# State-space step with its output kept channel by channel: column tiles for pairs of heads, gate and norm in the same layout

## The diff under test

A step's output now has channels on partitions. The inner product takes the scaled x of a head as weights (64 columns) and the decay matrix as the moving operand (128 columns); the two heads of a pair write to partitions 0 to 63 and 64 to 127 of one bank. The carried term is made in the same layout by four products with parts of the state as weights. The gate product has its operands exchanged, with four gate products for each sequence kept in sg. The output is gated without the norm's factor, split, and projected; the factor (reciprocal root of the mean square, per token) is applied when the projection is added to the sum. Squares are made by ScalarE, added in two halvings by GpSimd, and summed over partitions by a TensorE product with a column of 1/512. The decay per token is loaded from HBM as a broadcast (exc), made in the step phase in place of one row of par. The skip term x * D is made by ScalarE from cv, not by GpSimd. xs, dtx, xw, xd and bt have one buffer in place of two, and the last chunk of a sequence makes no xs, bt and xw. PLAN has the convolutions in other steps, with two of them for the sequence after the next begun one step earlier. The order on all engines is changed accordingly.

```diff
+            for j in range(4):
+                act.wait_ge(run, j + 1)
+                act.activation(exc[:, 4 * j:4 * j + 4, :].rearrange("h a t -> h (a t)"), pc[2 + j % 2][0:HEADS, :], ACT.Exp).then_inc(ex, 1)
...
-PLAN = [([("x", 0)], [("x", 1)]), ([("x", 2), ("g", 3)], [("x", 3)]), ([("x", 4), ("x", 5)], [("g", 4)]),
-        ([("g", 5)], [("g", 6)]), ([("g", 7), ("x", 0)], [("x", 1)]), ([("x", 2), ("x", 3)], [("x", 4)]),
-        ([("x", 5)], [("g", 0)]), ([("g", 1)], [("g", 2)])]
+PLAN = [([("g", 2), ("g", 3)], [("x", 2)]), ([("x", 3), ("g", 4)], [("x", 4)]), ([("x", 5)], [("g", 5)]),
+        ([("x", 0), ("g", 6)], [("x", 1)]), ([("g", 7)], [("x", 2)]), ([("x", 3)], [("x", 4)]),
+        ([("x", 5)], [("g", 0)]), ([("x", 0), ("g", 1)], [("x", 1)])]
+PLAN_FIRST = ([("x", 0), ("g", 3)], [("x", 1), ("x", 2)])
...
-        sg = sb("sg", [P, 4, 512])
+        sg = sb("sg", [P, 2, KD, SEQ])
         dab = sb("dab", [P, 2, HPG * P])
         dec = sb("dec", [P, 2, HPG * P])
         eye8 = sb("eye8", [P, HPG, P])
-        xs, dtx, xw, xd = (sb(n, [P, 2, 512]) for n in ("xs", "dtx", "xw", "xd"))
-        bt = sb("bt", [P, 2, P])
+        xs, dtx, xw, xd = (sb(n, [P, 512]) for n in ("xs", "dtx", "xw", "xd"))
+        exc = sb("exc", [P, 2, KD, P])
+        bt = sb("bt", [P, P])
         state = sb("state", [P, 512])
-        t1 = sb("t1", [P, 512])
-        y = sb("y", [P, 2, 512])
-        junk = sb("junk", [P, 512])
+        y = sb("y", [P, 2, KD * P])
+        yy = sb("yy", [P, KD * P])
         yt = sb("yt", [P, 2, KD * P], F32R)
-        ss = sb("ss", [P, 2])
+        mean = sb("mean", [P, 1])
...
+            def load_exc(hf, g, s):
+                for f in range(2):
+                    sp.dma_start(exc[f * HD:(f + 1) * HD, s % 2, :, :],
+                                 exc_dram.rearrange("(m f) t -> f m t", f=2)[f][bass.ds(g * KD, KD), bass.ds(hf * HT + s * P, P)]
+                                 .partition_broadcast(HD)).then_inc(exc_ld[s % 2], 16)
...
-            def x_parts(u, it, s):
-                b, c, r = s // 4, s % 4, s % 2
+            def x_parts(u, q, it, s):
+                b, c = s // 4, s % 4
                 if c == 0:
                     pool.wait_ge(par_ld[b], 32 * it + 32)
-                pool.wait_ge(xs_done, u + 2)
-                pool.tensor_tensor(heads(xw[:, r, :]), heads(xs[:, r, :]), bc(par[:, b, c, WDT_, :], HD), ALU.mult).then_inc(xw_done, 1)
-                pool.tensor_tensor(heads(xd[:, r, :]), heads(xs[:, r, :]), bc(dpar[:, b, :], HD), ALU.mult).then_inc(xd_done, 1)
+                if c < 3:
+                    pool.wait_ge(xs_done, 3 * q + c + 2)
+                    pool.wait_ge(b_done, 3 * q + c + 1)
+                    pool.tensor_tensor(heads(xw[:]), heads(xs[:]), bc(par[:, b, c, WDT_, :], HD), ALU.mult).then_inc(xw_done, 1)
+            def square_sum(u):
+                pool.wait_ge(sq_done, u + 2)
+                pool.tensor_tensor(yy[:, 0:2 * P], yy[:, 0:2 * P], yy[:, 2 * P:4 * P], ALU.add).then_inc(pair_done, 1)
+                pool.wait_ge(pair_done, u + 2)
+                pool.tensor_tensor(yy[:, 0:P], yy[:, 0:P], yy[:, P:2 * P], ALU.add).then_inc(sum_done, 1)
+            def scale_rows(v, r):
+                pool.wait_ge(ve_done, v + 2)
+                pool.tensor_tensor(rs[:, r:r + 1], ve[:, r:r + 1], half[:], ALU.pow).then_inc(rs_done, 1)
...
-            def x_and_m(u, it, s):
-                b, c, r = s // 4, s % 4, s % 2
-                dve.wait_ge(xs_done, u + 2)
+            def scaled(u, q, it, s):
+                b, c = s // 4, s % 4
+                if c < 3:
+                    dve.wait_ge(xs_done, 3 * q + c + 2)
+                else:
+                    dve.wait_ge(a_done, u + 2)
                 if c == 0:
                     dve.wait_ge(par_ld[b], 32 * it + 32)
-                dve.tensor_tensor(heads(dtx[:, r, :]), heads(p_turn[:]), bc(par[:, b, c, DT_, :], HD), ALU.mult).then_inc(dtx_done, 1)
-                dve.wait_ge(bt_done, u + 2)
+                dve.tensor_tensor(heads(dtx[:]), heads(p_turn[:]), bc(par[:, b, c, DT_, :], HD), ALU.mult).then_inc(dtx_done, 1)
+            def masked(u, q, s):
+                c, r = s % 4, s % 2
+                if c < 3:
+                    dve.wait_ge(bt_done, 3 * q + c + 2)
+                else:
+                    dve.wait_ge(a_done, u + 2)
                 dve.wait_ge(scan_done, u + 2)
                 d = dec[:, r, :].rearrange("p (h t) -> p h t", h=HPG)
                 dve.tensor_tensor(d, d, p_bg[:, P:2 * P].rearrange("p (o t) -> p o t", o=1).to_broadcast([P, HPG, P]),
                                   ALU.mult).then_inc(m_done, 1)
 
-            def low_part(v):
-                dve.wait_ge(c_done, v + 2)
+            def low_part(v, r):
                 dve.wait_ge(hi_done, v + 2)
-                dve.tensor_tensor(yt[:, 1, :], p_turn[:], yt[:, 0, :].bitcast(F32), ALU.subtract).then_inc(lo_done, 1)
+                dve.tensor_tensor(yt[:, 1, :], y[:, r, :], yt[:, 0, :].bitcast(F32), ALU.subtract).then_inc(lo_done, 1)
...
             def add_out(v, s):
                 dve.wait_ge(d_done, v + 2)
                 dve.wait_ge(sacc_done, v + 1)
-                dve.tensor_tensor(sacc[:, s, :], sacc[:, s, :], p_ou[:], ALU.add).then_inc(sacc_done, 1)
+                dve.wait_ge(rs_done, v + 2)
+                dve.scalar_tensor_tensor(out=sacc[:, s, :], in0=p_ou[:], scalar=rs[:, s % 2:s % 2 + 1], in1=sacc[:, s, :],
+                                         op0=ALU.mult, op1=ALU.add).then_inc(sacc_done, 1)
...
             def slot(hf, g, s, kind):
                 u, q, it = at(hf, g, s)
                 b, c, r = s // 4, s % 4, s % 2
                 mid, end = plan(s, kind)
 
+                if c == 0:
+                    if kind != "first":
+                        q_end(2 * it + s // 4 - 1)
+                    q_scale(it, s)
                 if c > 0:
                     dve.wait_ge(e_done, 3 * q + c + 1)
-                    dve.tensor_tensor(heads(t1[:]), heads(p_ye[:]), bc(par[:, b, c, EXC_, :], HD), ALU.mult).then_inc(t1_done, 1)
+                    dve.wait_ge(exc_ld[r], 32 * q + 32 if c == 2 else 64 * q + (32 if c == 1 else 64))
+                    dve.tensor_tensor(y[:, r, :], p_ye[:], exc[:, r, :, :].rearrange("p k t -> p (k t)"), ALU.mult).then_inc(t1_done, 1)
                     dve.wait_ge(t1_done, 3 * q + c + 1)
                     dve.wait_ge(xd_done, u + 2)
-                    dve.tensor_tensor(xd[:, r, :], xd[:, r, :], t1[:], ALU.add).then_inc(xt_done, 1)
+                    dve.tensor_tensor(y[:, r, :], y[:, r, :], xd[:], ALU.add).then_inc(xt_done, 1)
                     dve.wait_ge(xt_done, 3 * q + c + 1)
                 else:
                     dve.wait_ge(xd_done, u + 2)
-                dve.wait_ge(b_done, u + 2)
-                dve.wait_ge(c_done, (u if kind == "first" else u - 1) + 1)
-                dve.tensor_tensor(y[:, r, :], p_yi[:], xd[:, r, :], ALU.add).then_inc(y_done, 1)
+                dve.wait_ge(yi_done, u + 2)
+                dve.tensor_tensor(y[:, r, :], p_yi[:], y[:, r, :] if c > 0 else xd[:], ALU.add).then_inc(y_done, 1)
+                if c < 3:
+                    dve.wait_ge(b_done, 3 * q + c + 2)
                 if c == 0:
                     dve.wait_ge(s_done, 3 * q + 1)
                     dve.tensor_copy(state[:], p_ou[:]).then_inc(s_done, 1)
                 elif c < 3:
                     dve.wait_ge(st_done, 2 * q + c + 1)
                     dve.tensor_tensor(state[:], state[:], p_ou[:], ALU.add).then_inc(s_done, 1)
+                if c == 0:
+                    q_start(it, s)
                 if kind != "first":
-                    low_part(u - 1)
+                    low_part(u - 1, 1 - r)
                 if s == 1:
                     low_output(it, (2, 3))
-                if c == 0:
-                    if kind != "first":
-                        q_end(2 * it + s // 4 - 1)
-                    q_scale(it, s)
                 if not (kind == "last" and s >= SLOTS - 2):
                     scan(u + 2, it + (s + 2) // SLOTS, (s + 2) % SLOTS, u + 1)
                 for what, j in mid:
                     if what == "x":
-                        conv(q + 1, j, 1 - b)
+                        qx, _, bx = conv_for(q, it, s)
+                        conv(qx, j, bx)
+                if c == 0:
+                    dve.wait_ge(sg_done, GU * it + KD * b + KD + 1)
+                dve.wait_ge(sq_done, u + 2)
+                yk = y[:, r, :].rearrange("p (k t) -> p k t", k=KD)
+                dve.tensor_tensor(yk, yk, sg[:, b, :, c * P:(c + 1) * P], ALU.mult).then_inc(yn_done, 1)
                 if has_next(s, kind):
-                    x_and_m(u + 1, it + (s + 1) // SLOTS, (s + 1) % SLOTS)
-                dve.wait_ge(rs_done, u + 2)
-                dve.wait_ge(sg_done, u + 2)
-                dve.scalar_tensor_tensor(out=y[:, r, :], in0=y[:, r, :], scalar=rs[:, r:r + 1], in1=sg[:, s % 4, :],
```

(163 more changed lines are left out.)

136 lines of the change are left out of this document (78 added, 58 removed).

## What the kernel has to compute

```python
proj = einsum('bld,pd->blp', hidden_states, in_proj_w)      # L = 512 tokens, 4 sequences
gate, hbc, dt = proj[..., :I], proj[..., I:I + CONV_DIM], proj[..., -H:]   # H = 64 heads of P = 64 channels
xBC = silu(causal depthwise conv of 4 taps over hbc)
x, B, C = split(xBC)                                         # B, C: G = 8 groups of N = 128, 8 heads each
dt_p = softplus(dt + dt_bias);  dA = exp(-dt_p * exp(A_log))
state = state * dA_t + dtx_t * B_t                           # a scan over the tokens
y_t = einsum('bhpn,bhn->bhp', state, C_t)
y = y + x * D
yn = y * rsqrt(mean(y * y over the 512 channels of a group) + EPS) * norm_weight
out = einsum('bli,di->bld', yn * silu(gate), out_proj_w)
```

## The kernel as it stood

| what | value |
|---|---|
| time, median of 3 (lowest to highest) | 2831.85 us (2829.43 to 2834.56) |
| profiled execution: its own time, its span | 2834.62 us, 2832.0 us |
| share of the span busy: PE, DVE, ACT, POOL | 91%, 73%, 50%, 58% |
| 130 to 1440 us, busy of 1310 us: PE, DVE, ACT, POOL | 1213.84, 1132.85, 802.84, 1010.39 us |
| 130 to 1440 us, granted clock of TensorE, DMA share | 0.98, 0.43 |
| 2130 to 2832 us (tail), busy of 702 us: PE, DVE | 662.97, 287.73 us |

### One profiled run, no edit

How to read it: one execution, slowest core, us unless ns; L and a number is a source line. 1 busy time by engine, 2 the same in 40 slices (tenths; PEclk the granted TensorE clock), 3 DMA queues, 4 the chain that set the end, 5 groups by cost and what they waited for, 6 DMA issues and landing times. The chain is left out here.

```text
span 2832.0 us, 42142 instructions
## 1 busy us (share of the span) xinstructions
PE 2573.0 (91%) x12424; PEld 2047.4 (72%) x12424; DVE 2073.1 (73%) x2639; ACT 1420.4 (50%) x2411; POOL 1633.3 (58%) x1311
## 2 busy tenths in 40 slices
PE   6479999999999999999999999999977999999997
PEld 5257777777777777777777777777765888877775
DVE  5468888989889898888989888898972353453423
ACT  2236665666665666666566666666662221231211
POOL 1148787787878788787787878778770000150000
PEclk9889999999999999999999999999998999999999
DMA  5444433333443345454334444433325313232311
GB/s 182 129 92 74 78 73 87 64 83 74 66 80 74 83 74 144 92 67 81 75 82 72 72 74 67 84 75 83 60 51 155 106 61 105 92 93 97 87 45 53
DMA packets 276144, 239.55 MB, mean 85 GB/s; under 512 B 24592, under 2 KB 215184, under 8 KB 275872
## 3 DMA queue, kind: packets, MB, share of 16 engines
q1 hardware_dynamic: 274352, 232.97, 37.6%
q0 software_dynamic: 1712, 5.56, 0.6%
HBM read 196.67 MB, written 41.81 MB: 84 GB/s over the span
## 5 line engine op out<-in xcount | busy, mean ns | idle before, releaser
L653 POOL TENSOR_TENSOR m_q_acc<-m_q_acc,m_q_mask 128x576 f32<-128x576 f32 x448 | 685.7, 1531 | 322.0 <-ACT m_q_mask L906 272.7
L60 PE MATMUL m_p_in<-m_xn,m_wx 128*128 128x512 f32 x2304 | 565.2, 397 | 49.1 <-DVE m_cv L705 25.3
L60 PEld LDWEIGHTS m_p_in<-m_xn,m_wx 128*128 128x128 f32 x2304 | 428.5, 189 | 145.2 <-DVE m_cv L705 28.6
L705 DVE SCALAR_TENSOR_TENSOR m_cv<-m_p_in,m_cp,m_cv 128x511 f32<-128x511 f32 (+2 forms) x576 | 425.1, 742 | 46.2 <-ACT m_cv L868 32.7
L60 PE MATMUL m_p_ou<-m_ow,m_yt 128*128 128x512 f32 x1536 | 409.9, 418 | 9.6 <-DVE m_yt L733 6.2
L60 PE MATMUL m_p_gate<-m_wg,m_xn 128*128 128x512 f32 x1536 | 377.5, 395 | 6.1 <-ACT m_sg L880 6.1
L901 ACT ACTIVATE m_q_mask<-m_q_w 128x576 f32<-128x576 f32 x448 | 302.5, 675 | 135.2 <-POOL m_q_acc L653 75.0
L60 PEld LDWEIGHTS m_p_ou<-m_ow,m_yt 128*128 128x128 f32 x1536 | 294.5, 199 | 75.7 <-issue 7.6
L714 DVE TENSOR_TENSOR_SCAN m_dec<-m_dab,m_eye 128x1024 f32<-128x1024 f32 x128 | 339.2, 2650 | 0.0
L60 PEld LDWEIGHTS m_p_gate<-m_wg,m_xn 128*128 128x128 f32 x1536 | 286.2, 189 | 69.1 <-ACT m_sg L880 10.3
L906 ACT ACTIVATE m_q_mask<-m_q_mask 128x576 f32<-128x576 f32 x448 | 307.1, 685 | 14.2
(11 more groups left out here) (193 smaller groups left out, 3875.5 us busy)
## 6 DMA issues: line engine op xcount, KB each, us to landing
m_dab<-dat SPq DMA_DIRECT2D x128, 512.0 KB, 14.6
m_raw<-in_wx_dram SPq DMA_DIRECT2D x90, 256.0 KB, 5.3
m_raw<-in_ow_dram SPq DMA_DIRECT2D x64, 256.5 KB, 8.1
t_xn<-xnt SPq DMA_DIRECT2D x32, 512.0 KB, 6.6
m_raw<-in_wg_dram SPq DMA_DIRECT2D x62, 256.0 KB, 3.5
m_q_w<-in_w_dram SPq DMA_DIRECT2D x32, 288.0 KB, 6.4
dq<-m_q_res SPq DMA_DIRECT2D x32, 288.0 KB, 5.9
xnt<-n_xh SPq DMA_DIRECT2D x16, 512.0 KB, 2.9
```

What stands on the lines that cost most here:

```text
L60: last = pe.matmul(out, stat(a, k), mov(b, k), start=(n == 0), stop=(n == 3 * kt - 1))
L653: pool.tensor_tensor(q_acc[:], q_acc[:], q_mask[:, j % 2, :, :], ALU.subtract).then_inc(q_add, 1)
L705: dve.scalar_tensor_tensor(out=cv[:, b, j, d:SEQ], in0=p_in[j % 2][:, 0:SEQ - d], scalar=cp[:, j, 3 - d:4 - d], in1=cv[:, b, j, d:SEQ], op ...
```

## Measured

Change in run time: +5.5%.

| | before | after |
|---|---|---|
| time, median | 2832.05 us | 2988.34 us (2986.63 to 2990.7) |
| ratio, 95% interval | | 1.0553 (1.0534 to 1.0571) |
| span of the profiled execution | 2832.0 us | 2987.9 us |
| start to first inner product | 171.3 us | 176.6 us |
| first to last inner product (127 steps) | 1938.9 us | 2090.4 us |

The kernel became 5.5% slower, and 151 of the 156 us lie in the 127 steps between the first and the last inner product. The next fences are one and the same view, all engines over that stretch, first of the kernel before, then of the one after (columns: stretch, length, busy time and instructions of each engine, granted clock as a share of 2.4 GHz, DMA share, GB/s).

The account below looks back on a forecast made before the run. TensorE, busy 93%, was taken to pace the state-space stage; 0.76 us less work and 0.3 us less waiting a step, cut to about 0.7 of 1.06 us for VectorE, gave 90 us over 128 steps: 2745 us, range 2670 to 2838.

Parts of the forecast that it names:

- The inner product in column tiles: State-space step on TensorE: two heads stream at once, 1.15 us in place of 1.73, a gain of 0.58 us.
- The other terms of TensorE: State-space step: output transpositions save 0.37 us, B's 0.03; sum of squares adds 0.22; carried term worth the same.
- The sum of squares: TensorE in each state-space step: two added weight passes, 0.22 us by the pass price.
- the carried term: TensorE in each state-space step: four products of 128 columns, worth the same as the 0.85 us before.
- The forecast's slow case: Inner product: column tiles don't overlap, 0.9 us a step more, waits only move to VectorE; some 2890 us; slower: 0.20.
- TensorE loses 0.76 us a step: State-space stage: TensorE's work shrinks by about 0.76 us a step, all its terms together.
- The wait ahead of the transpositions into the next step shrinks by 0.3 us a step: TensorE's idle time, 0.58 us a step there, shrinks 0.3 us as transpositions no longer share the output's bank.
- The low part on VectorE costs 0.4 to 0.5 us more: VectorE's low part reads two SBUF operands: 1.175 us for such an addition, against 0.685 from PSUM.
- TensorE paces the stage: State-space stage: TensorE, busy 93% of 130 to 1440 us, sets the pace; VectorE, 86%, is close behind.
- two thirds: Share of TensorE's saving booked: about 0.7 of 1.06 us a step, as VectorE, needing 13.8 us, gives little room.
- The sum: Whole kernel: 128 steps times about 0.7 us is 90 us off, forecast as 2745 us.

## Afterwards

### Why the kernel became slower where faster was forecast

The main cause is a small transfer that comes too late, and it isn't part of what the change was about. The convolution parameters of the next group of channels lie in one tile that can be loaded only when the last convolution of the present group is done. The changed order of the convolutions begins two of the next group's convolutions one step earlier, in the very step in which that load is issued. ScalarE then waits 142.9 us in 15 groups for the parameters; behind it waits the variance, and behind that TensorE, 101.6 us at the transposition of B. With the parameters of those two blocks loaded two steps earlier and nothing else changed, the kernel took 2875.2 us in place of 2988.3: 113 of the 156 us. In the stage of the profiled executions TensorE's idle time fell by 74 us and its busy time by 34 us, at a granted clock of 0.96 in place of 0.94.

Point by point:

- **The inner product in column tiles: right.** It was taken at 1.15 us a step, between 0.87 (side by side) and 1.73 (one after the other), and took 1.03. With the heads reordered so that neighbours shared a tile it took 1.48. The Trainium skill, "TensorEngine Tiling (Array Packing)", Key Properties, says that different tiles can execute weight loads and products in parallel; these two numbers agree.
- **The other terms of TensorE: right in size.** The sum of squares was put at 0.22 us and took 0.24; the carried term was put at no change and went from 0.85 to 0.81 us. The forecast's slow case, column tiles that don't overlap and cost 0.9 us a step more, did not happen; that price is 115 us in all, and how it led to the 2890 us given for that case isn't worked out.
- **TensorE loses 0.76 us a step: wrong in what became of it.** That is 97 us in all, and TensorE's busy time in the stage fell by 38.4 us. The inner product went from 248.9 to 145.2 us and the 76.3 us of output transpositions went, against 52.6 us booked for the new sum of squares. But the three products with weights, of equal shape and as good as equal number, took 78.9 us more: the gate products rose from 366.6 to 435.0 us and the convolution inputs from 545.5 to 582.4, while the output projections fell from 400.7 to 374.3. The granted clock of the stage was 0.94 in place of 0.98. In the trace of a fourth step a gate product behind 2.28 us of idle time took 4.60 us at a granted clock of 0.63, and the one of the step before, with no such wait ahead of it, 3.01 us at 1.00. With the early parameters the gate products still took 427.1 us, so most of their growth does not come from the late load.
- **The wait ahead of the transpositions into the next step shrinks by 0.3 us a step: this is the step that failed.** It was argued from one bank that was no longer shared. The wait that it meant did go, 76.3 us ahead of the four transpositions of x, but 118.0 us came ahead of the transposition of B and the product of B with C behind it, so that at this place TensorE waited for 0.93 us a step in place of 0.60. New and longer waits elsewhere were put at nothing: the one for the halved squares is 54.9 us, the one ahead of the inner product went from 20.8 to 72.5 us, and the one ahead of the output projection from 3.3 to 39.8 us. In all, TensorE's idle time in the stage went from 124.4 to 314.3 us. The forecast followed the semaphores of that bank and the work of each engine, but did not ask of every tile that the new order reads earlier whether its load is issued earlier too. The new order moved the first use of the parameters from the fifth step to the fourth; their load stayed in the fourth.
- **The low part on VectorE costs 0.4 to 0.5 us more: right in direction, a little high, and not all.** It went from 0.685 to 1.03 us, 0.35 more. The gating grew as well, from 1.07 to 1.43 us, and the scan from 2.66 to 2.91, neither of which the sum had. These durations are not the operations' own: a gating of a quarter of the elements took 0.26 us at the least and 1.32 us in the median, and with GpSimd's additions made narrow the full gating fell from 1.35 to 0.78 us and the low part from 1.04 to 0.70. The Trainium skill, "SBUF — State Buffer", Who interferes with whom, says that a VectorE instruction with two SBUF inputs contends with a GpSimd instruction that reads SBUF; these runs agree.
- **TensorE paces the stage: wrong as a premise.** The 93% busy time was taken for the bound. In the kernel before, narrow additions on GpSimd, with TensorE's instructions unchanged, gave 2735.8 us, 97 us less. In the changed kernel with early parameters, an inner product slower by 64 us, of which 31 us showed in TensorE's busy time as a whole, changed the time by 1.5 us. Time taken off TensorE could therefore not be booked at two thirds, as the forecast did (0.7 of 1.06 us a step).
- **The sum.** 0.7 us in 128 steps is 90 us, which from 2832 us gives 2742 us, not the 2745 of the forecast; the 3 us decide nothing.

What is left with the early parameters in place is 43 us by the medians. In the profiled executions the stage is 43.7 us longer than before: 116 us more of TensorE's waiting (240.1 us against 124.4) less 72 us of its work (1742.5 against 1814.5). No single cause of it is shown. Leaving out GpSimd's halvings of the squares gave 23 us; cutting the third tap of the convolutions to 8 columns, with which VectorE was busy for 147 us less, gave 34 us; halving earlier in the first step of a sequence gave nothing, as the waits moved to places where VectorE is late. That fits a chain over ScalarE, GpSimd and VectorE in which each holds the other, and in which TensorE now waits for the halved squares (83.0 us) and for the variance (18.7 us) itself. A freer GpSimd alone does not bring TensorE's saving out: with narrow additions in both, the changed kernel with early parameters took 2766.1 us and the kernel before 2735.8, so 30 of the 43 us are still there. How the 43 us divide among the links of that chain stays open.

### What to carry to other kernels

When an order of work changes, list every tile that is now read earlier and look for its load: its issue must move by as much, and where it overwrites a tile in use, the tile has to be split or doubled. Read a busy share of 93% together with the waits of the other engines: take some work from the engine, or from another, before a saving on it is booked. A duration in the rows of an operation that reads two operands from SBUF can hold waiting for GpSimd, so compare its least with its median before pricing it.

### What the runs showed of the hardware

- Column tiles with fp32 operands: 16 passes of 64 weight columns and 128 moving columns took 1.03 us from start to start when the tile alternated from product to product, and 1.48 us when four products in a row used one tile.
- VectorE's operations on two SBUF operands took longer beside GpSimd's. Its product of 128 columns took from 0.26 to 1.55 us; its scan of 1024 columns had a mean of 2.91 us beside full additions on GpSimd and 2.43 beside narrow ones. In the other direction the traces show only that the two go together: in the kernel with early parameters GpSimd's power of a single column (m_rs) took 2.53 us where it began during the scan (at 1013.01 us) and 0.55 us where no scan ran (at 603.82 us).
